# A recommender's look-ups, dot products and layers on one core: dot products of two samples on 64 columns, low parts and first table in halves, a new order of tiles, no idle matmuls

### What is the reference?

```python
e = jnp.stack([tbl_0[ids[:, 0]], ..., tbl_25[ids[:, 25]]], axis=1)        # (512, 26, 128)
all_vecs = jnp.concatenate([dense_proj[:, None, :], e], axis=1)           # (512, 27, 128)
interactions = jnp.einsum('bnd,bmd->bnm', all_vecs, all_vecs)
rows, cols = np.triu_indices(27, k=1)
z = jnp.concatenate([dense_proj, interactions[:, rows, cols]], axis=1)    # 128 + 351 columns
h = jnp.concatenate([z, dense_proj], axis=1)                              # 607 columns
h = jnp.maximum(h @ W_top1 + b_top1, 0.0)                                 # 512
h = jnp.maximum(h @ W_top2 + b_top2, 0.0)                                 # 256
y = h @ W_top3
```

### What was edited?

The broadcast of the ids of group p is issued after the look-up of group p-1 (before: after that of group p-2). Low and high parts are made in halves, the first table is loaded in halves, and the ring of one-hots has seven places. One matmul of the dot products takes two samples: their vectors are padded to 32 slots, so that 64 columns are the weights, and the result is a 64x54 block whose two diagonal blocks are used. A tile's dot products fill all four banks of `ps_big`; layers 2 and 3 write to `ps_m`. Units 6 to 8 are transposed behind the dot products of tile 0, and the order of tiles, copies and activations changes on all three engines. The idle matmuls at the start are gone. The samples of a tile are permuted on the host for the dense rows and ids, and put back by the order of the copies.

```diff
@@ -72,18 +73,17 @@
     ROW_AT = {pc: sum(KINDS[:i]) for i, pc in enumerate(KINDS)}
     TABLES_TO = [sum(len(g) for g in HOT_GROUPS[:p + 1]) for p in range(NG)]
     NT = TABLES_TO[-1]
-    RING = 8
+    RING = 7
     SLOT_AT = [0]
     BUILT_TO = []
     for p in range(NG):
         SLOT_AT.append(SLOT_AT[-1] + (PC[p] // 2 if p == 0 else PC[p]))
         BUILT_TO.append(sum(PC[:p + 1]))
 
-    WARM = 14
     NU = len(UNITS)
     COLD = [f for unit in UNITS for f in unit if f is not None]
     assert sorted(COLD + [f for g in HOT_GROUPS for f in g]) == list(range(F))
-    UNITS_AFTER = [[], [0], [1, 2], [3], [4, 5], [6, 7]]
+    UNITS_AFTER = [[], [0], [1, 2], [3], [4, 5], []]
     DVE_UNITS = (9, 11, 13, 15)
 
     def moved_by_dve(s):
...
             dst = xT[:, bass.ts(t, P), UNIT_SLOTS[k]:UNIT_SLOTS[k] + 4]
             return copy(dst, ps_t[s % 2].rearrange("p v b -> p b v"))
 
-        def gram_columns(t, j, columns, c_rows):
+        def gram_columns(j, columns, c_rows):
             first, step = columns
-            own = ps_big[QUAD * j:QUAD * j + c_rows, 2 * (t % 2):2 * (t % 2) + 2, :]
-            own = own.rearrange("p a (q n) -> p n (a q)", n=QUAD)
-            a = first - COL0
+            own = ps_big[QUAD * j:QUAD * j + c_rows, :, :].rearrange("p a (q n) -> p n (a q)", n=2 * QUAD)
...
@@ -239,17 +235,25 @@
                 for a, e in ((0, SPLIT), (SPLIT, RP)):
                     queue.dma_start(raw[p][a:e, i], rows[a:e]).then_inc(table_in[j], 16)
 
+        def load_first(queue, half):
+            n = PC[0] // 2
+            rows = tables[HOT_GROUPS[0][0]].rearrange("(p c) d -> p c d", c=PC[0])
+            for a, e in ((0, SPLIT), (SPLIT, RP)):
+                queue.dma_start(raw[0][a:e, 0, half * n:half * n + n], rows[a:e, half * n:half * n + n]
+                                ).then_inc(first_in[half], 16)
+
         block = ctx.enter_context(nc.Block())
 
         @block.sync
         def _(sp):
-            sp.dma_start(idx[:, 0, :], ids_v[:, 0, :]).then_inc(idx_first, 16)
-            sp.dma_start(idx[:, 1:, :], ids_v[:, 1:, :]).then_inc(idx_rest, 16)
+            sp.dma_start(idx[:, 0, :], ids[:, 0, :]).then_inc(idx_first, 16)
+            load_first(sp, 1)
+            sp.dma_start(idx[:, 1:, :], ids[:, 1:, :]).then_inc(idx_rest, 16)
             load_tables(sp, 1)
-            sp.dma_start(dense_s[:, :, :], dense_v).then_inc(dense_in, 16)
+            sp.dma_start(dense_s[:, :, :], dense[:, :, :]).then_inc(dense_in, 16)
             for p in range(2, NG):
                 load_tables(sp, p)
-            sp.wait_ge(lo_ready, TABLES_TO[2])
+            sp.wait_ge(lo_ready, 2 * TABLES_TO[2])
             sp.dma_start(w1d[:, 0, :], w1[0:D, :]).then_inc(w1_in, 16)
             sp.dma_start(w1d[:, 1, :], w1[D + PAIRS:D + PAIRS + D, :]).then_inc(w1_in, 16)
             sp.dma_start(w1p[:, :, :], w1_pairs).then_inc(w1_in, 16)
...
@@ -301,11 +305,9 @@
             def look_up_first():
                 n = PC[0]
                 for part in range(2):
-                    if part == 0:
-                        pe.wait_ge(hi_ready, 1)
-                    else:
-                        pe.wait_ge(lo_ready, 1)
                     for c in range(n):
+                        if c % (n // 2) == 0:
+                            pe.wait_ge(hi_ready if part == 0 else lo_ready, c // (n // 2) + 1)
                         if part == 0:
                             pe.wait_ge(one_hot_ready, c + 1)
                         last = nc.tensor.matmul(ps_big[:, 0, :], part_of(hi if part == 0 else lo, 0, 0, c),
@@ -320,8 +322,8 @@
                 for c in range(PC[p]):
                     pe.wait_ge(one_hot_ready, BUILT_TO[p - 1] + c + 1)
                     if c == 0:
-                        pe.wait_ge(hi_ready, TABLES_TO[p])
-                        pe.wait_ge(lo_ready, TABLES_TO[p])
+                        pe.wait_ge(hi_ready, 2 * TABLES_TO[p])
+                        pe.wait_ge(lo_ready, 2 * TABLES_TO[p])
                     hot = one_hot[:, (SLOT_AT[p] + c) % RING]
                     for i in range(2):
                         for part in (hi, lo):
...
@@ -353,19 +355,22 @@
                 wait(pe, xT_dve, moved_by_dve(NU * (t + 1)))
                 pe.wait_ge(xT_act, moved_by_act(NU * (t + 1)))
                 if t == 0:
+                    pe.wait_ge(xT_padded, 1)
                     pe.wait_ge(group_moved, NG - 1)
                     pe.wait_ge(last_moved, 1)
-                elif t == 1:
-                    pe.wait_ge(group_moved, NG)
                 else:
-                    pe.wait_ge(y_copied, t - 1)
+                    pe.wait_ge(gram_dve, t)
+                    pe.wait_ge(gram_act, t)
                 for q in range(QUAD):
-                    bank, at = 2 * (t % 2) + q // 16, QUAD * (q % 16)
-                    for j in range(4):
-                        b = P * t + QUAD * j + q
-                        last = nc.tensor.matmul(ps_big[QUAD * j:QUAD * j + SLOTS, bank, at:at + COLS], xT[:, b, :],
-                                                xT[:, b, COL0:COL0 + COLS], start=True, stop=True,
-                                                tile_position=(0, QUAD * j))
+                    if t == 0 and q == QUAD // 2:
+                        pe.wait_ge(group_moved, NG)
+                    bank, at = q // 8, 2 * QUAD * (q % 8)
+                    for k in range(2):
+                        b = P * t + 64 * k + 2 * q
+                        last = nc.tensor.matmul(ps_big[64 * k:64 * k + 64, bank, at:at + 2 * COLS],
+                                                xT[:, b:b + 2, :].rearrange("p s n -> p (s n)"),
+                                                xT[:, b:b + 2, COL0:COL0 + COLS], start=True, stop=True,
+                                                tile_position=(0, 64 * k))
                 last.then_inc(dots, 1)
 
             def layer1(t):
...
@@ -375,10 +380,12 @@
                 pe.wait_ge(gram_dve, t + 1)
                 pe.wait_ge(gram_act, t + 1)
                 pe.wait_ge(denseT_ready, t + 1)
-                dense_x = denseT[:, t % 2, :]
+                dense_x = denseT[:, t, :]
                 for o in range(OC1):
                     if o >= 2:
                         pe.wait_ge(h1_act if o % 2 else h1_dve, 2 * t + 1)
+                    elif o == 1:
+                        wait(pe, y_copied, t)
                     nc.tensor.matmul(ps_h1(o), w1d[:, 0, bass.ts(o, P)], dense_x, start=True, stop=False)
                     for c in range(CHUNKS):
                         last = nc.tensor.matmul(ps_h1(o), w1p[:, c, bass.ts(o, P)], gram[:, t % 2, c, :],
...
@@ -388,58 +395,53 @@
             def layer2(t):
                 if t == 0:
                     pe.wait_ge(w2_in, 32)
-                for c in range(OC1):
-                    pe.wait_ge(h1_act if c % 2 else h1_dve, 2 * t + c // 2 + 1)
-                    for o in range(OC2):
-                        last = nc.tensor.matmul(ps_h2(t, o), w2s[:, c, bass.ts(o, P)], h1[:, c, :],
-                                                start=(c == 0), stop=(c == OC1 - 1))
-                        if c == OC1 - 1:
-                            last.then_inc(h2_sums[o], 1)
+                for o in range(OC2):
+                    for c in range(OC1):
+                        if o == 0 and c % 2 == 0:
+                            pe.wait_ge(h1_dve, 2 * t + 2)
+                        if o == 0 and c % 2 == 1:
+                            pe.wait_ge(h1_act, 2 * t + c // 2 + 1)
+                        last = nc.tensor.matmul(ps_h2(o), w2s[:, c, bass.ts(o, P)], h1[:, c, :], start=(c == 0),
+                                                stop=(c == OC1 - 1))
+                    last.then_inc(h2_sums[o], 1)
 
             def layer3(t):
+                pe.wait_ge(h2_act, t + 1)
+                pe.wait_ge(h2_dve, t + 1)
                 for c in range(OC2):
-                    pe.wait_ge(h2_act if c else h2_dve, t + 1)
-                    last = nc.tensor.matmul(ps_y(t), w3s[:, c:c + 1], h2[:, c, :], start=(c == 0),
+                    last = nc.tensor.matmul(ps_y, w3s[:, c:c + 1], h2[:, c, :], start=(c == 0),
                                             stop=(c == OC2 - 1))
                 last.then_inc(y_sums, 1)
 
-            def warm():
-                pe.wait_ge(still_ready, 1)
-                x = still[:]
-                for i in range(WARM):
-                    nc.tensor.matmul(ps_t[1][:, i % 4, :], x, x, start=True, stop=True)
-
-            warm()
             pe.wait_ge(ident_ready, 1)
-            for p in range(NG):
-                if p == 0:
-                    spread_ids(0)
-                    spread_ids(1)
-                    look_up_first()
-                else:
-                    look_up(p)
-                if p + 2 < NG:
-                    spread_ids(p + 2)
+            spread_ids(0)
+            look_up_first()
+            spread_ids(1)
+            for p in range(1, NG):
```

(159 more changed lines are left out.)

### Where does the old version spend its time?

How to read it: one execution, slowest core, us unless ns; L and a number is a source line. 1 busy time by engine, 2 the same in 40 slices (tenths; PEclk the granted TensorE clock), 3 DMA queues, 4 the chain that set the end, 5 groups by cost and what they waited for, 6 DMA issues and landing times.

```text
span 162.0 us, 3570 instructions
## 1 busy us (share of the span) xinstructions
PE 113.7 (70%) x1555; PEld 96.3 (59%) x1555; DVE 74.7 (46%) x153; ACT 55.8 (34%) x125; POOL 69.1 (43%) x68
## 2 busy tenths in 40 slices
PE   7849899999999998211110165699545999950894
PEld 7637587878788786111000064599444989940893
DVE  2197999997999930000000008357302472209201
ACT  3172472939392504000000008237302371309010
POOL 4788778787788777777777000000000000000000
PEclk9956999999999999755555555579995699998589
DMA  3999999999711112211122000000000000000000
GB/s 69 257 219 244 233 251 243 231 203 360 206 51 32 53 32 51 63 49 49 49 63 51 16 4 6 8 0 0 0 4 8 0 0 0 4 4 0 4 0 1
DMA packets 6758, 12.62 MB, mean 78 GB/s; under 512 B 2988, under 2 KB 4012, under 8 KB 6615
## 3 DMA queue, kind: packets, MB, share of 16 engines
q1 hardware_dynamic: 4646, 7.80, 20.5%
q0 software_dynamic: 1920, 3.94, 9.8%
q10 hardware_dynamic: 176, 0.66, 1.3%
HBM read 12.39 MB, written 0.00 MB: 76 GB/s over the span
## 4 chain that ended last, share of the span: by engine, by line
PE 58%; issue 25%; DVE 10%; ACT 5%; ACTq 1%; DVEq 0%
PE ps_big L328 22%; PE ps_m L384 12%; PE ps_big L366 10%; PE ps_m L382 4%; PE ps_big L311 3%; DVE lo L474 3%; PE ps_t L348 3%; DVE one_hot L468 3%; ACT table_mem L231 2%; PE ps_big L394 2%; DVE table_mem L231 1%; DVE table_mem L224 1%; PE ps_m L297 1%; ACT L601 1%; PE ps_big L402 1%
## 5 line engine op out<-in xcount | busy, mean ns | idle before, releaser
L283 POOL DMA_INDIRECT vecs<-in_tbl,idx x60 | 68.2, 1137 | 19.2 <-issue 18.0
L366 PE MATMUL ps_big<-xT 128*30 128x27 f32 x1024 | 17.1, 210 | 33.8 <-issue 33.1
L468 DVE TENSOR_SCALAR one_hot<-ids_b,row_no 125x1024 fp32r<-125x1024 f32 (+1 forms) x52 | 33.7, 699 | 7.2 <-ACT ids_b L601 4.6
L366 PEld LDWEIGHTS ps_big<-xT 128*30 128x30 f32 x1024 | 14.2, 128 | 36.9 <-issue 36.0
L328 PE MATMUL ps_big<-one_hot,hi 125*128 125x512 f32 x84 | 33.1, 395 | 0.8 <-DVE lo L474 0.7
L224 DVE COPY table_mem<-ps_big 30x128 f32<-30x128 f32 x32 | 9.0, 283 | 51.4 <-PE ps_big L366 51.0
L328 PE MATMUL ps_big<-one_hot,lo 125*128 125x512 f32 x84 | 32.7, 390 | 0.0
L224 ACT COPY table_mem<-ps_big 30x128 f32<-30x128 f32 x32 | 8.3, 259 | 45.5 <-PE ps_big L366 45.1
L384 PE MATMUL ps_m<-table_mem 128*128 128x128 f32 x128 | 21.4, 322 | 1.9 <-issue 1.9
L384 PEld LDWEIGHTS ps_m<-table_mem 128*128 128x128 f32 x128 | 20.1, 238 | 2.2 <-issue 2.2
L328 PEld LDWEIGHTS ps_big<-one_hot,hi 125*128 125x128 f32 x84 | 15.8, 188 | 4.6 <-issue 1.5
(11 more groups left out here) (40 smaller groups left out, 86.7 us busy)
## 6 DMA issues: line engine op xcount, KB each, us to landing
table_mem<-in_tbl SPq DMA_DIRECT2D x8, 448.0 KB
table_mem<-in_tbl SPq DMA_DIRECT2D x2, 560.0 KB
table_mem<-in_w_pairs SPq DMA_DIRECT2D x1, 1024.0 KB
vecs<-in_tbl,idx POOLq DMA_INDIRECT x60
table_mem<-in_tbl ACTq DMA_DIRECT2D x1, 560.0 KB
table_mem<-in_W_top SPq DMA_DIRECT2D x2, 256.0 KB
table_mem<-in_W_top SPq DMA_DIRECT2D x1, 512.0 KB
table_mem<-in_tbl SPq DMA_DIRECT2D x8, 52.0 KB
```

The costliest lines, as they stand in the source:

```text
L283: nc.gpsimd.indirect_dma_start(vecs[:, t % 2, COLD.index(f), :], None, tables[f], bass.IndirectOffsetOnAxis(ap=idx[:, t, f:f + 1].bitcast( ...
L366: last = nc.tensor.matmul(ps_big[QUAD * j:QUAD * j + SLOTS, bank, at:at + COLS], xT[:, b, :], xT[:, b, COL0:COL0 + COLS], start=True, stop ...
L468: nc.vector.tensor_scalar(dst, src, row, None, ALU.is_equal).then_inc(one_hot_ready, 1)
```

### What were the times without the change?

| | before |
|---|---|
| time, median of 3 | 164.88 us (164.56 to 164.97) |
| time of the profiled execution | 163.82 us |
| its span, from first to last instruction | 162.0 us |
| mean granted TensorE clock | 0.81 |
| TensorE matmuls busy | 113.7 us (70%) |
| TensorE weight loads busy | 96.3 us (59%) |
| VectorE busy | 74.7 us (46%) |
| ScalarE busy | 55.8 us (34%) |
| GpSimd busy | 69.1 us (43%) |

### What did the forecast say?

TensorE was taken as the limit in the look-ups. Look-ups end near 100 us, layer 1 starts near 115, 47 us follow: 162 to 163 us of span, 166 us of time predicted, range 155 to 175.

### Faster or slower?

Run time went up by 8.1%.

| | before | after |
|---|---|---|
| time, median of 10 | 164.34 us (161.80 to 165.33) | 184.73 us (176.17 to 187.24) |
| profiled execution, and its span | 163.82 us, 162.0 us | 180.05 us, 178.3 us |
| mean granted TensorE clock | 0.81 | 0.837 |
| TensorE matmuls busy | 113.7 us (70%) | 122.1 us (69%) |

The kernel became slower: ratio 1.081, 95% interval 1.067 to 1.095. The executions of the kernel after scatter in two groups, near 177 and near 185 us, and why was not tried; the ratio compares the lower group alone, and the profiled execution lies between the two.

What follows compares the result with a forecast made beforehand.

Steps and rivals of the forecast that it cites:

- Holes: Between two look-ups: broadcasts, id copies, one-hots and low parts no longer run ahead, some 7 us of waiting, five times.
- Clock: In the look-ups: after each wait TensorE's granted clock is lower, adding about 2 us per group.
- Behind layer 1: From layer 1 of the first tile to the end: tile 2's layers fill a hole, 47 us instead of 57.
- From the look-ups' end to layer 1: Dot products about 3 us a tile, second tile waits some 5 us for copies; from near 100 to near 115 us.
- By then the gathers pause […], so the trickle goes: At the first dot products: gathers pause as their next units are transposed later, so the 28.5 us trickle goes.

### Why was the prediction right in direction and wrong in size?

It said 166 us, slower with a chance of 0.51, range 155 to 175. The measured median is 184.73 us. The direction was in part luck: 166 us lay 1 us above the time known then (164.88 us), and 0.51 is hardly more than even.

**Main cause: the ids of a group of tables are broadcast one look-up later.** ScalarE's id copies and rounding, and VectorE's one-hots and low parts, all start from that broadcast and can no longer run while TensorE does the look-up before. With only that order put back, the rest of the change took 150.42 us (0.934 of the kernel before, 0.925 to 0.943), while the whole change took 1.081 of it: the order is worth the difference, 0.147 of the time before, or 24 us. That order alone, put into the kernel before (with ScalarE's first rounding ahead of its next id copies, as it needs), took it from 161.46 to 182.88 us (1.133, 1.122 to 1.144).

**Holes: right but for one.** The prediction counted 7 us of waiting between two look-ups, five times. The kernel after shows 7.6 us from one look-up's end to the next one's start (55.5 to 63.1 us), and 7.1 us (29.8 to 36.9 us) where most gathers were left out. One hole of the kernel after was 13.9 us long; what it holds beside the counted work is told below.

**Clock: right.** The prediction added 2 us to each look-up, for the lower clock after a hole. The mean granted clock in the stretch of the look-ups fell from 1.00 to 0.76, and 32 matmuls took 9.65 us instead of 7.54: in the look-up at 45.4 us they came every 0.43 us until 50.7 us, at the lower of the two levels (1.2 GHz), and every 0.23 us after that. The Trainium skill's page "TensorE: Matmul & The Clock Gate" (HAM oscillation — how this bites in real kernels) describes kernels in which TensorE waits between bursts and starts each one on the slow clock. The traces agree: TensorE had waited 12.3 us before that look-up, and its granted clock was 0.74.

**Behind layer 1: nearly right.** The prediction gave 47 us from the start of layer 1 on the first tile to the end, instead of 57; it was 48.5. Layers of tile 2 now fill the wait before the last tile, and the clock is 0.96 there.

**From the look-ups' end to layer 1: right in sum, in part by luck.** The prediction put a tile's dot products at 3 us and the second tile's wait for copies at 5 us, 11 us for two tiles, but wrote 15 (from 100 to 115 us) without a term for the rest. With the first tile's gathers alone the stretch took 15.7 us (99.3 to 115.0): dot products of 3.96 and 5.32 us, 5.9 us of waiting between them and half a microsecond before. In the kernel after it took 20.8 us (109.0 to 129.8).

**The step that failed: "By then the gathers pause […], so the trickle goes".** In the kernel before, TensorE's first dot products came a few at a time (the trickle: 4.57 us of work in 28.5 us), and this did belong to the gathers: without half of them that kernel took 134.53 us instead of 161.46. The prediction let this hindrance end with the move of the dot products and charged nothing for it elsewhere. But GpSimd issues gathers back to back until 43.6 us of the kernel after, in short groups until 102.8 us, and eight more from 114.4 to 124.0 us. It does pause while tile 0's dot products run, and these take 3.96 us. The last eight are released by the transposes of units 6 and 7, which the change itself puts between the dot products of tiles 0 and 1, and so they meet those of tile 1. Layer 1 started at 129.8 us, not at 115. With only the first tile's gathers, layer 1 started at 115.0 us and the kernel took 165.87 us, near the forecast; no execution of the kernel after was shorter than 176.17 us, so the gathers cost it at least 10 us. Of the 14.8 us between the starts of layer 1 in the two profiled executions, 9.7 us arise before the look-ups end (109.0 against 99.3 us) and 5.1 us between there and layer 1.

Two places show where engines stood. ScalarE's timeline in the kernel after:

```profile
16.57 2.19 ACT L590 CAST hi<-table_mem 125x512 fp32r<-125x512 f32 x4
39.00 1.07 ACT L612 COPY ids_b<-ps_m 125x512 f32<-125x512 f32 x2 [20.25 <-remote]
```

The broadcast that this copy needs had ended at 32.5 us; it started 6.5 us later, and the trace names no releaser inside the core. With the first tile's gathers alone the same copy started as its broadcast ended (30.5 us): this wait is 6.5 of the 9.7 us. And GpSimd's timeline around the dot products of tile 1 (first and last of the eight gathers), then TensorE's:

```profile
114.36 0.94 POOL L287 DMA_INDIRECT vecs<-in_tbl,idx  x1 [11.57 <-PE ps_t L350]
...
123.10 0.94 POOL L287 DMA_INDIRECT vecs<-in_tbl,idx  x1 [0.30 <-issue]
```

```profile
119.25 2.64 PE L370 MATMUL ps_big<-xT 128*64 128x54 f32 x44
...
122.83 0.47 PE L370 MATMUL ps_big<-xT 128*64 128x54 f32 x4 [0.46 <-issue]
124.26 0.47 PE L370 MATMUL ps_big<-xT 128*64 128x54 f32 x3 [0.96 <-issue]
...
125.71 4.11 PE L370 MATMUL ps_big<-xT 128*64 128x54 f32 x75 [0.46 <-issue]
```

After 44 recorded matmuls they come a few at a time, every 0.7 to 1.4 us, until 125.7 us; GpSimd's last gather ended at 124.0 us.

**What stays open.** That gathers hold up other engines is shown by leaving them out. That they do so by delaying the delivery of instructions is not shown. For it speak waits marked "issue" (the profile shows nothing that the engine waits for) or without a releaser in the core, and that no packet of an instruction queue was recorded from 60 to 94 us of the kernel before, where without half of the gathers seven came in a stretch of 34 us. The Trainium skill's page "Runtime: NRT & Kernel Launch" (Instruction fetch mechanics) says that an engine fetches its next instructions by a DMA queue of its own while it runs the present ones, mostly hidden; here 28.5 us were not hidden, if this is what happened. Against it speaks that the waits ended before the next instruction packet was recorded: in the kernel before the trickle at 93.2 us, the packet after 94 us; in the kernel after ScalarE's wait at 39.0 and the trickle at 125.7 us, with no instruction packet from 30 to 48 and from 114 to 128 us. The trickle also outlasted GpSimd's last gather, by 4.1 us in the kernel before (89.1 to 93.2 us) and 1.7 us after. And other stretches with gathers had such packets (one from 54 to 57 us of the kernel before). Where the 4.7 us between the profiled execution (180.05 us) and the median (184.73 us) arise is open too.

### What carries over to other kernels?

Where one engine's in-order stream starts the preparation of the next stage, moving that start by one stage turns a full overlap into a sum: follow a stage's first signal through every engine to the instruction that uses it, and put it at least that far ahead. A change of many parts should be taken apart before it is judged: here one part alone cost 21 us in the kernel before, and without it the others gained 6.6%. And when a stall marked "issue" goes on about as long as another engine's indirect gathers, leave the gathers out once and look: here the long stall went with them, while three stops of 1.8 to 2.0 us in the same dot products stayed. Such a stall can come back at another place, as it did in the dot products of tile 1, if the changed order lets gathers run there.

### What did the runs show of the hardware that I had not expected?

The hindrance by gathers is not TensorE's alone: with the broadcasts late, ScalarE stood 6.5 us after its signal had come, and with the first tile's gathers alone it did not. With the broadcasts early and the rest of the change kept, VectorE stood 18.9 us in five waits with no releaser in the core, between 24 and 50 us, most of that time while gathers ran; that these waits too come from the gathers is likely, but that kernel was not run without them. On TensorE it was 28.5 us with 4.57 us of work in the kernel before. It is not everywhere, either: in the look-ups of that kernel (15.8 to 62.8 us) GpSimd was busy for 37.9 us and TensorE still for 98%. Half the gathers left out was worth 27 us there (161.46 to 134.53), though in the trace of before the 16 DMA engines were only 19% busy during the trickle.
